# Linear attention multiplied into its projection, normalisation folded into the energy weights, attended values kept with pixels on the partitions

**Profile.** The page is one execution under the profiler, slowest core; times in us unless marked ns, Lnnn a source line. Parts: engine busy times, 40 slices in busy tenths (PEclk is TensorE's granted clock), DMA queues, the critical chain, the costliest instruction groups (busy, mean ns, idle before and its releaser), DMA issues.

```text
span 798.5 us, 9550 instructions
## 1 busy us (share of the span) xinstructions
PE 686.6 (86%) x2952; PEld 470.9 (59%) x2952; DVE 591.0 (74%) x790; ACT 498.0 (62%) x715; POOL 536.1 (67%) x248
## 2 busy tenths in 40 slices
PE   4999979799889889899879879899979775798987
PEld 3844568476666458575665457565765453566743
DVE  6999299989767887989778887989778893334400
ACT  3754548975488758975498758875498754223730
POOL 3389869797788598797778698797778677000000
PEclk9999999999799899999799989999799987899999
DMA  5000020000000220000000220000000020000000
GB/s 202 1 1 0 0 106 1 2 1 0 1 1 1 80 80 0 0 0 0 0 0 0 79 80 0 0 0 0 0 0 0 26 79 0 1 1 0 1 26 27
DMA packets 4802, 15.95 MB, mean 20 GB/s; under 512 B 672, under 2 KB 928, under 8 KB 3744
## 3 DMA queue, kind: packets, MB, share of 16 engines
q1 hardware_dynamic: 4768, 15.56, 5.2%
HBM read 11.37 MB, written 4.19 MB: 19 GB/s over the span
## 4 chain that ended last, share of the span: by engine, by line
PE 52%; DVE 15%; ACT 14%; issue 12%; POOL 5%; DMA 1%; ACTq 0%; DVEq 0%; POOLq 0%; SPq 0%
PE ps L571 9%; PE ps L497 7%; PE ps L547 6%; DVE ps L965 5%; ACT prod L776 4%; PE ps L586 4%; PE ps L450 3%; PE ps L454 3%; PE ps L451 3%; PE ps L625 3%; PE ps L507 3%; PE ps L520 2%; POOL rows L1195 2%; POOL conv L1195 2%; PE ps L562 2%
## 5 line engine op out<-in xcount | busy, mean ns | idle before, releaser
L1195 POOL TENSOR_TENSOR conv<-conv,prod 128x930 f32<-128x930 f32 (+4 forms) x192 | 428.4, 2265 | 104.9 <-ACT prod L776 101.1
L965 DVE SCALAR_TENSOR_TENSOR ps<-raw,dw_sb,ps 128x960 f32<-128x960 f32 (+4 forms) x290 | 348.5, 1202 | 12.7 <-issue 4.4
L776 ACT ACTIVATE prod<-raw,dw_sb 128x930 f32<-128x930 f32 (+4 forms) x228 | 248.7, 1108 | 84.6 <-POOL conv L1195 74.0
L571 PE MATMUL ps<-kv,oc 128*128 128x512 f32 x256 | 113.0, 600 | 2.7 <-ACT kv L906 2.7
L1195 POOL TENSOR_TENSOR rows<-rows,prod 128x930 f32<-128x930 f32 (+4 forms) x36 | 81.8, 2273 | 13.5 <-ACT prod L776 10.8
L571 PEld LDWEIGHTS ps<-kv,oc 128*128 128x128 f32 x256 | 48.9, 192 | 62.5 <-issue 58.2
L1120 DVE TENSOR_REDUCE small<-ps 128x1 f32<-128x1024 f32 x32 | 39.2, 1224 | 47.2 <-PE ps L547 47.2
L562 PE MATMUL ps<-mask_sb,rows 128*128 128x128 f32 x256 | 40.0, 302 | 29.3 <-ACT kv L906 20.4
L520 PE MATMUL ps<-sd,rows 128*128 128x144 f32 x256 | 46.0, 307 | 16.7 <-DVE kv L1027 12.9
L625 PE MATMUL ps<-oc,proj_sb 128*128 128x512 f32 x128 | 56.0, 595 | 1.2 <-ACT oc L802 0.7
L562 PEld LDWEIGHTS ps<-mask_sb,rows 128*128 128x128 f32 x256 | 30.8, 152 | 42.6 <-ACT kv L906 23.7
(11 more groups left out here) (107 smaller groups left out, 1074.0 us busy)
## 6 DMA issues: line engine op xcount, KB each, us to landing
rows<-x_dram SPq DMA_DIRECT2D x4, 1024.0 KB, 4.9
x<-x_dram SPq DMA_DIRECT2D x4, 1024.0 KB, 4.8
out_dram<-x SPq DMA_DIRECT2D x8, 512.0 KB, 3.1
conv<-wqkv_dram SPq DMA_DIRECT2D x1, 768.0 KB, 4.5
conv<-fg_dram SPq DMA_DIRECT2D x1, 512.0 KB, 5.5
proj_sb<-proj_dram SPq DMA_DIRECT2D x1, 512.0 KB, 7.3
pw_sb<-pw_dram SPq DMA_DIRECT2D x1, 384.0 KB, 6.5
conv<-hw_dram SPq DMA_DIRECT2D x1, 256.0 KB, 5.7
```

What stands on the lines that cost most here:

```text
L571: mm = pe.matmul(ps[:, 4 + c, :], ht[:, j, c * P:(c + 1) * P], pt[:, j, :], start=(j == 0), stop=(j == NB - 1))
L776: act.activation(dst, view, ACT.Copy, scale=weight(t, i)).then_inc(prod_ready, 1)
L965: return dve.scalar_tensor_tensor(dst, view, w, before, ALU.mult, ALU.add)
L1195: pool.tensor_tensor(total, total, product, ALU.add).then_inc(conv_pool, 1)
```

**Old kernel.**

- time before, median of 3 runs: 802.56 us (802.17 to 802.64)
- the profiled execution: its own time, its span: 800.25 us, 798.5 us
- PE (TensorE matmul) busy: 686.6 us, 86%
- DVE (VectorE) busy: 591.0 us, 74%
- POOL (GpSimd) busy: 536.1 us, 67%
- ACT (ScalarE) busy: 498.0 us, 62%
- mean granted TensorE clock: 0.949 of full speed
- the chain that ended last: PE 52%, DVE 15%, ACT 14%, issue 12%, POOL 5%

**Reference program.**

```python
qkv = x @ [wq; wk; wv].T                       # 768 channels
pw  = grouped_1x1(depthwise_5x5(qkv))          # 768 channels, groups of 8
f   = concat(qkv, pw)                          # 64 heads, d = 8: 32 raw, 32 pw
query, key, value = relu(f.q), relu(f.k), f.v
value_pad = concat(value, ones)
scores = einsum('bhdn,bhen->bhde', value_pad, key)
out    = einsum('bhde,bhen->bhdn', scores, query)
out    = out[:, :, :-1] / (out[:, :, -1:] + 1e-15)
x1 = batchnorm(proj @ out) + x                 # proj: 256 x 512

norm = (x1 - mean) / sqrt(var + 1e-5)          # per channel, over the pixels
energy = (f_w @ norm + f_b).T @ (g_w @ norm + g_b)   # 1024 x 1024
att = softmax(energy, axis=-1)
result = o_w @ ((h_w @ x1 + h_b) @ att.T) + o_b + x1
```

**Patch.**

- `outputs` and `out_transposes` go. The block diagonal of the scores is transposed (`score_transposes`) and multiplied with its half of the projection (`fused_weights`), which gives a matrix `mb` of 256x256 per kind. The denominators of all 1024 pixels are made in one bank, 32 heads by four quarters of the pixels (`denominators`), inverted there, spread over the channels by 16 small matmuls in place of the eight blocks' division, and multiplied into the queries. The projection is `mb` times the scaled queries.
- x1 is split into `hi` and `lo` half a channel tile at a time. It isn't normalised any more: 1/std is multiplied into rows and columns of `fg` for each image (`fold`), and the mean comes in by the bias `t_b` and the row constants.
- The exponentials are transposed as they are. `values` has the pixels on the partitions (128 x 256 per block, one block at a time), and the division by the row sum is multiplied in as the block is added to a transposed x1 (`x1_t`). The output is stored with pixels on the partitions, in four parts, and turned on the host. The bias of the output goes into `ht`, whose drain moves from ScalarE to VectorE.
- The energies have one pair of banks instead of two. The loops over the images are written out. CARRY (the taps of the convolution that are left for the next image's start) is 18 instead of 16, and the tables that place taps and products are new.

```diff
...
-CARRY = 16
+CARRY = 18
...
+                    load_residual(b + 1)
+                for q in range(STORES):
+                    blocks = slice(q * NB // STORES, (q + 1) * NB // STORES)
+                    sp.wait_ge(d_free, D_AT["v", b] + (q + 1) * NB // STORES)
+                    sp.dma_start(out[b][:, blocks, :], x1_t[:, blocks, :]).then_inc(stored, 16)
+            sp.wait_ge(stored, 16 * STORES * B)
...
+            def score_transposes(slot, scores_slot):
+                pe.wait_ge(d_free, scores_slot + 1)
+                dst = a_slot(slot)
+                for h in range(CK):
+                    mm = pe.transpose(dst[:, h * P:(h + 1) * P], s_masked[:, h, :], ident)
+                mm.then_inc(a_full, 1)
...
+            def denominators(slot, scores_slot, q, q_done):
...
-                for j in range(D_OUT):
-                    wait_slot(d_free, base + j, D_BANKS)
-                    dst = d_bank(slot + j)
-                    for h in range(CK):
-                        mm = pe.matmul(dst[:, h * SDW:(h + 1) * SDW], qp[:, h, j * P:(j + 1) * P],
-                                       sd[:, h, :], start=True, stop=True)
-                    mm.then_inc(d_full, 1)
...
-                    mm.then_inc(a_full, 1)
+                dst = d_slot(slot)
+                for h in range(CK):
+                    for g in range(QUARTERS):
+                        mm = pe.matmul(dst[HEADS * g:HEADS * (g + 1), 0:QUARTER], kd[:, HEADS * h:HEADS * (h + 1)],
+                                       q[:, h, g * QUARTER:(g + 1) * QUARTER], start=(h == 0), stop=(h == CK - 1))
+                mm.then_inc(d_full, 1)
...
+            def fused_weights(slot, st_slot, kind):
...
+                for h in range(CK):
+                    mm = pe.matmul(dst[:, h * C:(h + 1) * C], s_t[:, h, :], proj_sb[:, CK * kind + h, :],
+                                   start=True, stop=True)
+                mm.then_inc(a_full, 1)
+            def spread_denominators(slot, dens, h):
+                pe.wait_ge(den_ready, dens)
+                banks = [d_slot(slot + 2 * h + i) for i in range(2)]
+                for i in range(2):
+                    if i == 1:
+                        pe.wait_ge(bc_part, CK * (dens - 1) + h + 1)
+                    for half in range(2):
+                        g = 2 * half + i
+                        mm = pe.matmul(banks[half][:, i * QUARTER:(i + 1) * QUARTER],
+                                       head_rows[HEADS * g:HEADS * (g + 1), h, :],
+                                       den[HEADS * g:HEADS * (g + 1), :], start=True, stop=True)
+                    if i == 0:
+                        mm.then_inc(bc_part, 1)
+                mm.then_inc(d_full, 2)
...
-                if i >= 2:
-                    pe.wait_ge(exp_done, 8 * b + i - 1)
+                if i > 0:
+                    pe.wait_ge(exp_done, NB * b + i)
                 q = slice(i * P, (i + 1) * P)
...
-                pe.wait_ge(*rows_count(b, i))
+                pe.wait_ge(exp_done, NB * b + i + 1)
...
-            def values(b, q):
...
-                for c in range(CK):
-                    for j in range(NB):
-                        mm = pe.matmul(ps[:, 4 + c, :], ht[:, j, c * P:(c + 1) * P], pt[:, j, :],
-                                       start=(j == 0), stop=(j == NB - 1))
-                    mm.then_inc(pv_full, 1)
...
+            def values(b, i):
+                pe.wait_ge(t_free, 16 * b + 2 * (i + 1))
+                dst = d_slot(D_AT["v", b] + i)
+                for j in range(NB):
+                    mm = pe.matmul(dst[:, 0:C], pt[:, i % PT_BUFS, j, :], ht[:, j, :],
+                                   start=(j == 0), stop=(j == NB - 1))
+                mm.then_inc(d_full, 1)
...
+            def output_weights(b, u):
+                pe.wait_ge(x1_hi, D_PROJ * b + (CK if u < D_HT // 2 else D_PROJ))
+                dst = d_slot(D_AT["ht", b] + u)
+                for i in range(2):
+                    n = slice((2 * u + i) * P, (2 * u + i + 1) * P)
+                    for k in range(CK):
+                        mm = pe.matmul(dst[:, i * C:(i + 1) * C], x1[:, k, n], oh_w[:, k, :],
+                                       start=(k == 0), stop=(k == CK - 1))
...
+                    dst = d_slot(D_AT["proj", b] + u)
                     for k in range(2 * CK):
-                        mm = pe.matmul(d_bank(s), proj_sb[:, k, c * P:(c + 1) * P],
-                                       oc[:, k, h * HALF:(h + 1) * HALF], start=(k == 0), stop=(k == 2 * CK - 1))
+                        q = q_raw[:, b % 2] if k < CK else qp
+                        mm = pe.matmul(dst, mb[:, k, c * P:(c + 1) * P], q[:, k % CK, h * HALF:(h + 1) * HALF],
+                                       start=(k == 0), stop=(k == 2 * CK - 1))
                     mm.then_inc(d_full, 1)
...
-                    wait_slot(a_free, a0 + s, A_BANKS)
+                    score_transposes(A_AT["st_raw", b + 1], D_AT["sc_raw", b + 1])
+                output_weights(b, 0)
+                output_weights(b, 1)
+                if with_next:
+                    fused_weights(A_AT["mb_raw", b + 1], A_AT["st_raw", b + 1], 0)
+                output_weights(b, 2)
+                output_weights(b, 3)
...
+                for u in range(A_X1T):
+                    dst = a_slot(A_AT["x1t", b] + u)
                     for i in range(2):
-                        n = slice((2 * u + i) * P, (2 * u + i + 1) * P)
                         for k in range(CK):
-                            mm = pe.matmul(a_bank(s)[:, i * C:(i + 1) * C], x1[:, k, n], oh_w[:, k, :],
-                                           start=(k == 0), stop=(k == CK - 1))
+                            n = (2 * u + i) * P
+                            mm = pe.transpose(dst[:, i * C + k * P:i * C + (k + 1) * P], x1[:, k, n:n + P], ident)
...
+                dst = d_slot(D_AT["fold", b])
+                for c in range(CK):
+                    pe.wait_ge(rstd_ready, CK * b + c + 1)
+                    for k in range(CK):
+                        mm = pe.matmul(dst[:, k * C + c * P:k * C + (c + 1) * P],
+                                       stat_rstd[:, c:c + 1].to_broadcast([P, P]), ident, start=True, stop=True)
...
-                        mm = pe.matmul(d_bank(s)[:, i:i + 1], nf[:, k, i * P:(i + 1) * P], row_v[:, k:k + 1],
+                        mm = pe.matmul(dst[:, i:i + 1], x1[:, k, i * P:(i + 1) * P], rstd_v[:, k:k + 1],
                                        start=(k == 0), stop=(k == CK - 1))
                 mm.then_inc(d_full, 1)
-                pe.wait_ge(norm_hi, CK * (b + 1))
...
-                    s = do["t"] + u
-                    wait_slot(d_free, d0 + s, D_BANKS)
+                pe.wait_ge(d_free, D_AT["fold", b] + 1)
+                for u, (c, h) in enumerate(UNITS):
                     cols, m = slice(h * HALF, (h + 1) * HALF), slice(c * P, (c + 1) * P)
-                    split_product(d_bank(s), [(fg_hi[:, k, m], fg_lo[:, k, m], hi[:, k, cols], lo[:, k, cols])
...
-                                  lambda: pe.wait_ge(norm_lo, CK * (b + 1)) if u == 0 else None).then_inc(d_full, 1)
...
+                energy(b, 0)
+                if with_next:
+                    spread_denominators(D_AT["bc_raw", b + 1], 2 * b + 3, 0)
+                energy(b, 1)
+                if with_next:
+                    spread_denominators(D_AT["bc_raw", b + 1], 2 * b + 3, 1)
+                p_transposes(b, 0)
+                for i in range(2, NB):
+                    if i == NB // 2:
+                        pe.wait_ge(d_free, D_AT["t", b] + D_T)
+                    energy(b, i)
+                    p_transposes(b, i - 1)
+                    values(b, i - 2)
+                p_transposes(b, NB - 1)
+                values(b, NB - 2)
+                values(b, NB - 1)
+                pe.wait_ge(t_free, 16 * (b + 1))
...
+                for u, (c, h) in enumerate(UNITS):
+                    cols = slice(h * HALF, (h + 1) * HALF)
+                    act.wait_ge(x1_ready, D_PROJ * b + u + 1)
+                    act.copy(x1[:, c, cols], d_bank(D_AT["proj", b] + u))
+                    act.activation(hi[:, c, cols], d_bank(D_AT["proj", b] + u), ACT.Copy).then_inc(x1_hi, 1)
+                    products(PRODUCTS_X1[u])
...
+                act.wait_ge(fold_ready, b + 1)
+                act.activation(fold_hi[:], d_bank(D_AT["fold", b]).rearrange("p (k m) -> p k m", k=CK),
+                               ACT.Copy).then_inc(fold_hi_ready, 1)
...
-                def normalise(i):
-                    act.wait_ge(exp_done, 8 * b + i + 1)
-                    act.wait_ge(rcp_ready, 8 * b + i + 1)
-                    row = rows[:, i % ROW_BUFS, :]
-                    act.mul(row, row, row_rcp[:, i:i + 1]).then_inc(rows_act, 1)
...
+            def scores(slot):
+                dve.wait_ge(d_full, slot + 1)
```

(113 more changed lines are left out.)

786 lines of the change are left out of this document (335 added, 451 removed).

**Estimate beforehand.** TensorE, busy 86% of the span, was taken to bound the kernel. Less work and fewer waits, 17 + 19 + 7 + 8 - 15 = 36 us, of which some 28 pass through, gave 774 us, between 750 and 797.

**Outcome.** Change in run time: -3.1%.

| | before | after |
|---|---|---|
| time, median | 802.37 us (4 runs) | 776.98 us (4 runs) |
| ratio | | 0.9693, 95% interval 0.9667 to 0.9718 |
| span of the profiled execution | 798.5 us | 775.1 us |
| PE busy, idle | 686.6 us, 111.9 us | 689.9 us, 85.2 us |
| DVE, ACT, POOL busy | 591.0, 498.0, 536.1 us | 572.2, 462.5, 531.5 us |

The kernel is 25 us faster, and TensorE is busy as long as it was. What went is its idle time, 26.7 us of it; the new work it does takes about as long as the old work that was removed.

The account below looks back on a forecast made before the run.

Parts of the forecast that it names:

- TensorE's work falls by about 17 us: On TensorE, 62.9 us of outputs and transposes go; small matmuls, fused weights, transposes and fold come; 19 us growth if nothing overlaps.
- Denominators in 32-column pieces cost about 7 us: In the linear attention, four 32-column pieces side by side would bring the denominators' small matmuls on TensorE to 7 us.
- Waits fall by 19 + 7 + 8 us, and 15 us are new: TensorE's waits on outputs and transposes, divided rows and row copies shrink; single energy pair, denominator chain and fold add 15 us.
- The full engines beside it let 28 of 36 us through: During the next image's convolution VectorE, GpSimd and ScalarE are almost full, so some 28 of 36 us saved pass on.
- ScalarE loses 36.8 us of divisions, so waits for its copies fall: In the attention, ScalarE drops 36.8 us of divisions, so part of TensorE's 20.4 us waiting on transposed-row copies goes.
- The strongest way to the other side, 812 us: Small matmuls run one after another, 36 us more, and the single energy pair holds TensorE each block; slower had 0.10.

**Why the prediction was right, and which of its steps missed.**

The prediction was 774 us, between 750 and 797, with 0.86 on faster; measured were 776.98 us against 802.37 us. The direction came for one of the two reasons that it gave, less waiting of TensorE, and not for the other, less work on it. The nearness of the total is in part luck: it had TensorE's work fall by 17 us and its waits by 19 us, less 8 us that would not come through. Measured, the work grew by 3.3 us and the waits fell by 26.7 us, and that difference is the whole gain of 23.4 us in the span.

The main cause of the gain is the stage ahead of the projection in the three images that have a next one beside them. It took 62.4 us and takes 53.5 us (image 1), because the linear attention now goes through the projection's weights: the eight blocks of outputs, each divided by VectorE and transposed back, are replaced by one product of the scores with the projection and one scaling of the queries. With the linear attention alone put back as it was, the kernel took 808.07 us instead of 776.98 us, and each of these images 177.2 to 179.3 us, as before the change (177.6 to 179.0 us), instead of 166.5 to 168.5 us. So with the other two parts alone there is no gain. The tables of the other parts and the larger carry of taps stayed in that kernel, placed as for the new linear attention; they were not tried by themselves.

Why that stage pays so directly is shown by two runs. Nine idle matmuls per image (nobody reads them), 31.6 us over the four images, put into it brought the kernel to 803.07 us; idle copies on VectorE, 25.2 us, brought it to 800.79 us. Each of them costs as much as the whole gain. The queries wait for the denominators, the denominators for the scores, the projection for the scaled queries, so TensorE and VectorE alternate and neither has slack to lend.

Step by step:

- *TensorE's work falls by about 17 us.* It grew by 3.3 us. The spreading of the denominators was put at 14 us for 64 matmuls of 32 rows and took 26.6 us; the fused weights, put at 7 us, took 10.6 us; fold and its products, put at about 7 us, took 10.3 us. The values were said to keep their time, as they keep their columns; in twice as many matmuls of half the width they took 120.1 us instead of 113.0 us. The projection was not in the sum and went from 56.0 to 59.7 us; in the last image its 32 records ran at a granted clock of 0.85 in 16.7 us, before at 1.00 in 14.0 us, so there a part of it ran at 1.2 instead of 2.4 GHz.
- *Denominators in 32-column pieces cost about 7 us.* They took 9.4 us, 0.15 us per matmul against 0.44 us for one of 128x256 with all 128 columns. The Trainium skill, TensorE: Matmul & The Clock Gate, "Part 3: Packing small matmuls — row/col tiling", says that matmuls in separate column or row groups run at the same time; this trace agrees for the columns, where four start within 20 ns. The two 32-row pieces of a pair start 7 ns apart too, but the 64 took 0.42 us each: in the kernel the second pair waits until the first has ended, and a pair takes 0.70 us from its start to its end, so four pieces took 1.47 us at the full clock. In the preparation and in the last image, four times in all, they took 2.5 us at a granted clock of 0.50 (1.2 GHz).
- *Waits fall by 19 + 7 + 8 us, and 15 us are new.* That is 19 us net; TensorE's idle time fell by 26.7 us, from 111.9 to 85.2 us. This step carried the result, but not by its own terms. The waits that it removed were 37.4 us (19.0 of the outputs and their transposes, 7.1 on divided rows, 11.3 on the copies of transposed rows), near its 34 us. The new ones were put at 15 us and are about 36 us: 13.3 us at the single pair of energy banks, which it named, 6.4 us at the spreading, 4.5 us of the scores for the scaled queries, 4.1 us of their transposes for the masked scores, and 7.6 us of the product `ht` for VectorE's `lo`. What made up for it were 24 us of waits that it did not count and that went too: 12.4 us for the convolution at an image's start, 6.0 us on the normalised rows, 5.6 us on the last image's pointwise queries; 4.3 us of this came back as a longer wait of the last image's queries for VectorE's taps. The 12.4 us are also gone in the kernel with the old linear attention put back, so they don't hang on that part; which of the others or of the new tables took them away was not tried.
- *The full engines beside it let 28 of 36 us through.* The full engines beside it did not hold TensorE's work back in this stage. The idle matmuls put ahead of the projection lengthened the three images with a full VectorE, ScalarE and GpSimd beside them by 6.8 to 7.1 us each, and the last image by 6.2 us. The three images alone gained 32.1 us, and 8.7 us were lost elsewhere, for which the prediction had no term: 4.1 us in the preparation and 4.6 us in the last image. In the preparation VectorE does five taps ahead of the masked scores in place of two, TensorE waits 4.1 us for them, and all that it does from there to image 0 runs at a granted clock of 0.50; before the change it waited 0.7 us there and the clock was 1.00. In the last image the stage ahead of the projection is 2.3 us shorter; TensorE waits 7.0 us there for VectorE's last taps, but before it waited 13.6 us for the convolution. The loss lies between the projection and the energies, at a lower clock and with the new work, as the two lines below show. Whether the larger carry of taps makes these waits was not tried.

  Before, then after: the stretch and its length, the busy time of PE, of its weight loads, of DVE, ACT and POOL, the granted clock and the DMA share:

```profile
694.20:728.60 34.40, 31.93 (x120) 21.15 (x120) 13.24 (x21) 6.99 (x10) 1.59 (x2) 0.95 0.00 1
664.00:706.60 42.60, 40.45 (x157) 27.45 (x158) 16.21 (x32) 9.05 (x16) 1.10 (x2) 0.86 0.00 1
```

- *ScalarE loses 36.8 us of divisions, so waits for its copies fall.* The divisions as such were worth little. Put back with the reciprocal taken at once behind the exponential, they brought the kernel to 782.03 us, 5 us more. Put back with the reciprocal behind VectorE's wait for the values and the division at the start of ScalarE's next block, they brought it to 853.37 us. What the unnormalised rows remove is a detour from ScalarE through VectorE's queue, and its price depends on where in the two queues it stands; in the kernel before it was 7.1 us of TensorE's waits.
- *The sum over the parts.* In image 1 the attention became 5.9 us shorter and the stretch from projection to energies 4.3 us longer. With the linear attention put back these two parts together left the time at 1.0083 of before. So together the folded normalisation and the new form of the values bring nothing there, and the worth of each alone is open: with the old attention put into the changed kernel it took 833.18 us, in which 8.2 us (image 1) lie in a stage that the old attention hardly touches; the normalisation alone was not put back.
- *The strongest way to the other side, 812 us.* For this the small matmuls would have had to run one after another, and TensorE to stand at the single pair of energy banks through maximum and exponential in each block. The small matmuls took 36.0 us, between the 21 us that were counted and the 57 us of this case. TensorE's waits for the banks are 13.3 us, as the transposes and values of earlier blocks and the spreading are placed there; with the old linear attention put back, and so without the spreading, they are 22.6 us.

**What to carry to other kernels.**

In a stage where two engines take turns, a microsecond on either costs about a microsecond, while one on an engine that only serves the side may cost a seventh (5 us for ScalarE's 34 us of divisions); an idle copy or matmul put in the stage measures which it is in one run. Ask of every small operation between two engines not how long it takes but what stands before it in its queue: the same 32 reciprocals and divisions cost 5 us in one place and 76 us in another. And a kernel whose side work has been fitted into gaps can't be taken apart by putting one piece back unless the gaps are fitted again, so a loss found in that way is an upper bound.

**What the runs showed of the hardware.**

VectorE instructions with two SBUF operands, and multiplications by one factor per partition from SBUF to SBUF, took far longer while GpSimd was adding. The subtraction of 128x1024 that makes `lo` took 3.32 us beside GpSimd's adds and 1.22 us in the last image, where GpSimd had nothing left (shortest, median and longest):

```profile
L1094 DVE TENSOR_TENSOR lo<-rows,hi x8: 1218/3319/3329, 200.9 to 719.0; 128x1024 fp32r<-128x1024 f32 x8
```

In the changed kernel the same subtraction reads one operand from PSUM and takes 0.67 to 0.68 us for half the columns, whatever GpSimd does. The idle multiplications of 128x256 took 0.34 us at best and 1.66 us in the median. The Trainium skill, SBUF — State Buffer, "🔬 SBUF: two separate sides", says that VectorE, with two SBUF inputs or in a two-port mode, and GpSimd share a pair of ports as an exclusive lock held for a whole instruction; these numbers agree with it, as the extra 2.1 us of the subtraction is less than one of GpSimd's adds, 2.23 us each. An idle load on VectorE is better read from PSUM here: copies of 128x256 from there took 0.42 us each, as expected, beside the same adds.
